# Order of the up-matmuls, one tensor for all experts' weights, and one load of the expert's number a tile

### What does this kernel compute?

```python
def step(prev_h, xw_t):                       # x @ Wx + b is done ahead
    next_h = jnp.tanh(xw_t + prev_h @ Wh)
    return (next_h, next_h)
x = x + hs
...
shared = jax.nn.silu(xf @ w1) * (xf @ w3) @ w2
s = jax.nn.sigmoid((jnp.concatenate([xf, tf], axis=-1) @ router_W).astype(jnp.float32))
_, topk_idx = jax.lax.top_k(s + router_bias, 2)            # of 8 experts
...
h = jax.nn.gelu(jnp.einsum('nc,ech->enh', xf, W1e), approximate=False)
y = jnp.einsum('enh,ehc->enc', h, W2e)
routed = jnp.einsum('ne,enc->nc', combine, y)
x = x + (shared + routed) / 3
```

### What does the change do?

The two weight tensors of the experts become one, `we`, in which an expert's four parts (first matrix high, low, second matrix high, low) lie side by side; the split of the weights at the start runs expert by expert. The up-matmuls of a tile go through output block, then inner block, then the three products, with the high weight used for both halves of the input in turn, and all of them wait for the low half of the input. Each output block is an accumulation group of its own. The expert's number is loaded once a tile.

```diff
-        we1 = sb("we1", [P, E * 2 * PART], f16)
-        we2 = sb("we2", [P, E * 2 * PART], f16)
+        we = sb("we", [P, E * 4 * PART], f16)
...
-                    task("act", ("xg hi", k), 0.6, ("T", k), ("U lo", k - 1) if k else None)
+                    task("act", ("xg hi", k), 0.6, ("T", k), ("U", k - 1) if k else None)
                     halves("xg lo", k, 0.42, ("xg hi", k))
-                    task("pe", ("U hi", k), 0.0565, ("xg hi", k), ("y", k - 1, 1) if k else None, count=JC * KC * HIGH)
-                    task("pe", ("U lo", k), 0.0565, ("U hi", k), ("xg lo", k, 1), count=JC * KC)
-                    task("act", ("gelu", k), 0.6, ("U lo", k))
+                    task("pe", ("U", k), 0.0565, ("xg lo", k, 1), ("y", k - 1, 1) if k else None, count=JC * KC * 3)
+                    task("act", ("gelu", k), 0.6, ("U", k))
...
-            w, r = divmod(g - SHARED_JOBS, 2 * E)
-            e, kp = divmod(r, 2)
+            e, r = divmod(g - SHARED_JOBS, 4)
+            w, kp = divmod(r, 2)
             return (W1e, W2e)[w][e, kp * 2 * P:(kp + 1) * 2 * P, :]
...
         def pe_tile_up(pe, t, e, lo, hi, o):
             for i in range(lo, hi):
-                tt, r = divmod(i, JC * KC)
-                j, k = divmod(r, KC)
-                q, u = THREE[tt]
+                j, r = divmod(i, KC * 3)
+                k, tt = divmod(r, 3)
+                q, u = ((0, 0), (0, 1), (1, 0))[tt]
                 if i == 0:
-                    pe.wait_ge(xg_hi, (t + 1).v())
-                if i == HIGH * JC * KC:
                     pe.wait_ge(xg_ready, ((t + 1) * 2).v())
-                mm = nc.tensor.matmul(o[:, j * P:(j + 1) * P], we1[:, ds(e + (q * PART + k * C + j * P), P)],
-                                      xgp[:, u, k, :], start=(i == 0), stop=(tt == 2 and k == KC - 1), skip_group_check=True)
+                mm = nc.tensor.matmul(o[:, j * P:(j + 1) * P], we[:, ds(e + (q * PART + k * C + j * P), P)],
+                                      xgp[:, u, k, :], start=(r == 0), stop=(r == KC * 3 - 1))
...
                 mm = nc.tensor.matmul(part(half, o), hidt[:, u, k, :],
-                                      we2[:, ds(e + (q * PART + k * C + half * (C // 2)), C // 2)],
+                                      we[:, ds(e + ((2 + q) * PART + k * C + half * (C // 2)), C // 2)],
...
-                    if what == "U hi":
+                    if what == "U":
                         if lo == 0 and (t0 + k).above(0):
                             pe.wait_ge(y_ready, ((t0 + k) * 2).v())
                         pe_tile_up(pe, t0 + k, e[k], lo, hi, tb)
-                    if what == "U lo":
-                        pe_tile_up(pe, t0 + k, e[k], JC * KC * HIGH + lo, JC * KC * HIGH + hi, tb)
-                        if hi == JC * KC:
-                            e2[k] = pe_expert(pe, t0 + k)
...
                     pe_tile_up(pe, t + (f + 1), e[f + 1], 0, JC * KC * 3, FLUSH_UP[(f + 1) % 2])
-                    e2[f + 1] = pe_expert(pe, t + (f + 1))
...
-            nc.vector.tensor_scalar(which[:, i:i + 1], tm2[:, :], -2.0 * PART, 2.0 * PART * E, ALU.mult, ALU.add)\
+            nc.vector.tensor_scalar(which[:, i:i + 1], tm2[:, :], -4.0 * PART, 4.0 * PART * E, ALU.mult, ALU.add)\
```

More of the change, by code:

```diff
@@ L525, in step_no @@
             return n * U + s
-        up_tmp = we2[:, 0:JS * 2 * 2 * KC * P].rearrange("p (j w q k c) -> p j w q k c", j=JS, w=2, q=2, k=KC)
-        down_tmp = we2[:, JS * 2 * 2 * KC * P:JS * 2 * 2 * KC * P + JS * 2 * C]\
-            .rearrange("p (j q c) -> p j q c", j=JS, q=2)
+        UP_TMP, DOWN_TMP, FIRST_TMP = (E - 3) * 4 * PART, (E - 3) * 4 * PART + JS * 4 * KC * P, E - 3
+        assert DOWN_TMP + JS * 2 * C <= E * 4 * PART
+        up_tmp = we[:, UP_TMP:DOWN_TMP].rearrange("p (j w q k c) -> p j w q k c", j=JS, w=2, q=2, k=KC)
+        down_tmp = we[:, DOWN_TMP:DOWN_TMP + JS * 2 * C].rearrange("p (j q c) -> p j q c", j=JS, q=2)
         SHARED_JOBS = 12
@@ L559, in piece_place @@
                 return down_tmp[:, (g - 8) * 2 + half, q, :]
[L560 to L563, removed]
+            e, r = divmod(g - SHARED_JOBS, 4)
+            w, kp = divmod(r, 2)
+            o = (4 * e + 2 * w + q) * PART + (2 * kp + half) * C
+            return we[:, o:o + C]
         def piece_source(i):
@@ L598, in parts_store @@
             sp.dma_start(scu.rearrange("j p n -> p j n"),
-                         we2[:, 0:JS * 4 * KC * P].rearrange("p (j n) -> p j n", j=JS)).then_inc(parts_out[0], 16)
+                         we[:, UP_TMP:DOWN_TMP].rearrange("p (j n) -> p j n", j=JS)).then_inc(parts_out[0], 16)
             sp.dma_start(scd.rearrange("j p n -> p j n"),
-                         we2[:, JS * 4 * KC * P:JS * 4 * KC * P + JS * 2 * C].rearrange("p (j n) -> p j n", j=JS))\
+                         we[:, DOWN_TMP:DOWN_TMP + JS * 2 * C].rearrange("p (j n) -> p j n", j=JS))\
               .then_inc(parts_out[1], 16)
@@ L975, in pe_expert @@
         def pe_expert(pe, t):
-            return pe.value_load(which[0:1, slot(t):slot(t) + 1], min_val=0, max_val=(E - 1) * 2 * PART)
+            return pe.value_load(which[0:1, slot(t):slot(t) + 1], min_val=0, max_val=(E - 1) * 4 * PART)
         def pe_tile_x(pe, t, lo, hi, o):
@@ L1017, in pe_unit @@
             m, t0 = n - 1, first_tile(n)
-            e, e2 = [None] * pl.tiles, [None] * pl.tiles
+            e = [None] * pl.tiles
             for s in range(U):
@@ L1032, in pe_unit @@
                         pe_tile_up(pe, t0 + k, e[k], lo, hi, tb)
-                    if what == "U lo":
-                        pe_tile_up(pe, t0 + k, e[k], JC * KC * HIGH + lo, JC * KC * HIGH + hi, tb)
-                        if hi == JC * KC:
-                            e2[k] = pe_expert(pe, t0 + k)
                     if what == "D hi":
-                        pe_tile_down(pe, t0 + k, e2[k], lo, hi, tb)
+                        pe_tile_down(pe, t0 + k, e[k], lo, hi, tb)
                     if what == "D lo":
-                        pe_tile_down(pe, t0 + k, e2[k], JC * 2 * HIGH + lo, JC * 2 * HIGH + hi, tb)
+                        pe_tile_down(pe, t0 + k, e[k], JC * 2 * HIGH + lo, JC * 2 * HIGH + hi, tb)
                     if what == "ROWS":
@@ L1081, in _ @@
             t = Num(FIRST[NU + 1])
-            e, e2 = [None] * FLUSH, [None] * FLUSH
+            e = [None] * FLUSH
             for f in range(-2, FLUSH):
@@ L1106, in _ @@
                         pe.wait_ge(y_ready, ((t + (f - 1)) * 2).v())
-                    pe_tile_down(pe, t + f, e2[f], 0, JC * 2 * 3, FLUSH_DOWN[f % 2])
+                    pe_tile_down(pe, t + f, e[f], 0, JC * 2 * 3, FLUSH_DOWN[f % 2])
         def act_step(act, n, s, seed=True):
@@ L1229, in act_split @@
                 act.wait_ge(staged[i // 2 % 2], 16 * (i // 4 + 1))
-            if i == 2 * SHARED_JOBS + 4 * E:
+            if i == 2 * SHARED_JOBS + 8 * FIRST_TMP:
                 act.wait_ge(parts_out[0], 16)
```

### What does the profiler show before the change?

The page is one execution under the profiler, slowest core; times in us unless marked ns, Lnnn a source line. Parts: engine busy times, 40 slices in busy tenths (PEclk is TensorE's granted clock), DMA queues, the critical chain, the costliest instruction groups (busy, mean ns, idle before and its releaser), DMA issues.

```text
span 3293.2 us, 200930 instructions
## 1 busy us (share of the span) xinstructions
PE 3080.4 (94%) x81456; PEld 2858.3 (87%) x81456; DVE 2010.2 (61%) x11277; ACT 1547.9 (47%) x11117; POOL 440.6 (13%) x443
## 2 busy tenths in 40 slices
PE   6798899999999999999999999999999999999886
PEld 5687889999989999999989998999999899999765
DVE  5566666666666666666666666666666566666532
ACT  5455555454445444544444454444444444444211
POOL 0000001101111111011111110111111111111232
PEclk7688989999999999999999999999999999999997
DMA  6743433333333333333333333333333333333310
GB/s 210 271 134 121 128 110 106 102 90 94 100 94 99 100 100 95 95 96 90 103 91 100 100 100 87 100 90 97 103 94 101 88 103 106 90 92 87 103 40 1
DMA packets 139631, 338.48 MB, mean 103 GB/s; under 512 B 25949, under 2 KB 25949, under 8 KB 138720
## 3 DMA queue, kind: packets, MB, share of 16 engines
q1 hardware_dynamic: 115456, 275.09, 28.8%
q0 software_dynamic: 23264, 50.52, 5.2%
HBM read 275.90 MB, written 60.63 MB: 102 GB/s over the span
## 4 chain that ended last, share of the span: by engine, by line
PE 85%; DVE 5%; issue 4%; ACT 3%; DMA 2%; DVEq 0%; SPq 0%; POOLq 0%; ACTq 0%
PE zb L841 24%; PE zb L849 23%; PE shared_up L947 11%; PE tile_up_and_down L996 10%; PE tile_up_and_down L1010 5%; PE shared_down L960 5%; PE inputs_and_routes L905 3%; ACT hp L1116 2%; DVE pre L1283 2%; PE inputs_and_routes L983 1%; DVE hp L1290 1%; PE inputs_and_routes L996 1%; DMA stream<-shared_up_parts 1%; DVE tile_room L1429 1%; DVE acc L1412 1%
## 5 line engine op out<-in xcount | busy, mean ns | idle before, releaser
L1116 ACT ACTIVATE hp<-pre 128x4 f16<-128x4 f32 x4096 | 824.0, 201 | 1544.7 <-DVE pre L1283 1543.4
L841 PE MATMUL zb<-hp,wh 128*128 128x32 f16 x32768 | 1158.6, 178 | 107.1 <-ACT hp L1116 79.8
L841 PEld LDWEIGHTS zb<-hp,wh 128*128 128x128 f16 x32768 | 1039.8, 97 | 200.1 <-ACT hp L1116 143.3
L849 PE MATMUL zb<-hp,wh 128*128 128x32 f16 x32768 | 1183.3, 177 | 23.1 <-issue 20.0
L849 PEld LDWEIGHTS zb<-hp,wh 128*128 128x128 f16 x32768 | 1012.1, 96 | 30.8 <-issue 24.2
L1283 DVE TENSOR_REDUCE pre<-zb 128x4 f32<-128x12 f32 x4096 | 678.9, 170 | 564.5 <-PE zb L849 468.8
L1290 DVE TENSOR_TENSOR hp<-hist,hp 128x4 f16<-128x4 f32 x4096 | 669.5, 164 | 548.4 <-ACT hist L1118 479.0
L1118 ACT ACTIVATE hist<-pre 128x4 f32<-128x4 f32 x4096 | 788.3, 193 | 0.0
L947 PE MATMUL shared_up<-x1p,stream 128*128 128x128 f16 x6144 | 463.8, 222 | 18.9 <-DMA stream<-shared_up_parts 12.8
L996 PE MATMUL tile_up_and_down<-tile_room,we 128*128 128x128 f16 x3456 | 375.2, 227 | 14.5 <-ACT tile_room L1181 11.1
L947 PEld LDWEIGHTS shared_up<-x1p,stream 128*128 128x128 f16 x6144 | 362.9, 99 | 24.1 <-DMA stream<-shared_up_parts 14.0
(11 more groups left out here) (132 smaller groups left out, 1946.0 us busy)
## 6 DMA issues: line engine op xcount, KB each, us to landing
stream<-shared_up_parts SPq DMA_DIRECT2D x256, 512.0 KB
stream<-shared_down_parts SPq DMA_DIRECT2D x256, 256.0 KB, 2.7
xn<-in_x SPq DMA_DIRECT2D x64, 128.0 KB
x_rows_all<-tile_room SPq DMA_DIRECT2D x4, 2048.0 KB, 10.2
tile_room<-in_L_cond_W1e SPq DMA_DIRECT2D x16, 512.0 KB, 4.3
out<-tile_room SPq DMA_DIRECT2D x4, 2048.0 KB, 11.4
x_rows_all<-acc SPq DMA_DIRECT2D x64, 128.0 KB, 2.5
out<-acc SPq DMA_DIRECT2D x64, 128.0 KB
```

The lines of the kernel that those rows point to most:

```text
L841: nc.tensor.matmul(zs[:, to, j, 0:REP * B], wpart(wh, 1, k, (H * to + j) * P, P), h[:, k:k + 1, 0, :, 0].to_broadcast([P, REP, B]), start= ...
L849: mm = nc.tensor.matmul(zs[:, to, j, B:B + REP * B], wpart(wh, 0, k, (H * to + j) * P, P), h[:, k:k + 1, :, :, 0].to_broadcast([P, REP // ...
L1116: nc.scalar.activation(hp[:, s % 2, k, 0, :, :], pre[:, k, :, :], ACT.Tanh, scale=1.0 / WS)\
```

### How fast was the old version?

| | before |
|---|---|
| median of 3 runs | 3291.55 us (3284.65 to 3292.9) |
| the profiled execution | 3294.97 us |
| its span | 3293.2 us |
| TensorE matmuls busy | 3080.4 us, 94% |
| TensorE weight loads busy | 2858.3 us, 87% (they overlap the matmuls) |
| VectorE busy | 2010.2 us, 61% |
| ScalarE busy | 1547.9 us, 47% |
| GpSimd busy | 440.6 us, 13% |
| granted TensorE clock, 520 to 3000 us | 0.97 to 0.98 of full speed |
| instructions | 200930 |

### What did the forecast say?

The prediction took TensorE to bound the kernel where the change acts, with 85% of the chain of waits: 3291.55 us, minus 23 for the dropped load, plus 3 for the later start, gives 3271 us, range 3220 to 3298.

### What happened to the run time?

Faster: a run takes 1.5% less time than it did.

| | before | changed |
|---|---|---|
| median | 3292.23 us (3284.65 to 3292.95, 4 runs) | 3243.6 us (3238.8 to 3245.62, 4 runs) |
| ratio, 95% interval | | 0.9851 [0.9838, 0.9865] |
| the profiled execution, its span | 3294.97, 3293.2 us | 3245.62, 3243.7 us |
| TensorE matmuls busy | 3080.4 us | 2992.2 us |
| granted TensorE clock over the span | 0.944 | 0.951 |

What follows compares the result with a forecast made beforehand.

Steps and rivals of the forecast that it cites:

- The step that failed: Up-matmuls: 32 address operations a tile, 46 ns each, stay in series with the weight loads in the new order, total unchanged.
- 115 us of register work that might hide: Up-matmuls, fast side: 2496 register operations of 46 ns could hide behind the repeated address's matmul; a small part given a chance.
- The load of the expert's number: Behind each tile's last up-matmul: dropping one of two loads saves 0.29 us, 23 us over 78 tiles; 37 if fully exposed.
- The late start: Up-matmuls wait for both halves of the low part, one or two steps later per tile; about 3 us, mostly last tiles.
- The feared case: Later start lengthens each tile's chain, plan leaves later steps empty: 40 us of waits against 23 gained, 3308 us; slower 0.18.

### Why was the prediction wrong in size?

**Direction and bounds.** It forecast 21 us faster, in a range of 3220 to 3298 us; 48.6 us faster was measured. The direction, and TensorE as what bounds the kernel between the recurrent steps, were right.

**The step that failed: "I expect them in series with the weight loads again; the cost moves ..., total unchanged".** This was said of the 32 register operations a tile that compute the addresses of the expert's weights. Their number and length did stay (2496 of 46 ns, before and after). Their cost did not. In the old order 32 matmuls in a row each needed a new address, which the sequencer delivers every 124 ns while the array needs 55, and then came 16 that needed none and gave nothing back. Spread, two in every three, they leave the third matmul time to pass inside the sequencer's 124 ns: the stretches of ten matmuls take 0.77 us at the median in place of 1.09, and the intervals from one up-matmul to the next fell by 69.5 us over the span. An estimate from the same figures (16 matmuls of 55 ns in 78 tiles) gives 69. The time gained is less. With the order alone put back the kernel went from a ratio of 0.985 (0.982 in a second set of runs) to 0.997, 39 to 48 us; where the rest is lost again was not traced down. The forecast had even named this, 115 us of register work that might hide, and gave it only a small part of a chance. The trace of before held the test: the records of single instructions show that the sequencer, and not the array, sets the pace in the first pass.

**The load of the expert's number: 23 us forecast.** It was read from one place in the old order, 0.29 us. With the load put back into the changed kernel it costs 34 to 43 us; with the old order as well, 15 us. So 23 was too small for the kernel as it now is and too large for the one it was read from. One place is a poor sample: what a load costs depends on what stands around it.

**The late start: 3 us forecast, 5 measured, and that they are near is in part luck.** With order and second load both put back, the ratio is 1.0016 [1.0006, 1.0027]; that is the late start with its plan and the single tensor, which no run parts. The forecast charged most of its 3 us to the last tiles, where no recurrence runs. There the waits in front of the up product grew by 18 us (25.4 to 43.2), since two pieces of VectorE work stand in the chain where one of ScalarE stood. In the stretch with recurrence, time was gained that the forecast had not counted: 20 fewer steps without filler, 12 us less from such steps to the next (112.9 to 101.2). In the changed kernel, where the up product of a last tile is also 1.1 us shorter, the stretch behind the last recurrent step grew by only 6 us, from 214.7 to 220.7.

**The plan.** The feared case, in which the later start packs the static plan tighter and leaves later steps empty, was priced at 40 us and did not come: steps without filler became fewer, 204 in place of 224.

**The cause of the measured outcome** is that the up product of a tile was bound by TensorE's sequencer and not by its array, and the change relieves the sequencer twice. It spreads the matmuls that need no new address among those that do: 20 us by itself with two loads, 39 to 48 us with one. And it drops half of the loads of the number: 15 us in the old order, 34 to 43 in the new. Taken from the kernel before in turn: 5 us lost by the late start, 20 us gained by the order, 34 to 43 by the load, 49 to 58 in all, and 48.6 measured. These parts are differences between the same ratios, so that they add up tests nothing; what bears the cause is that each part put back by itself makes the kernel slower by more than its interval, and that with fixed addresses in the up product, no register operations at all, another 47 to 56 us went. That a block of weights is used for both halves one right after the other has no part in it: with the low weight's matmul put between them the ratio is 0.9857 [0.9834, 0.9881].

### What carries over to other kernels?

Where addresses come from a register, look at the sequencer's own records beside the matmuls: if the distance between two register operations is longer than a matmul, the order should spread the instructions that need no new address, and gains that the count of operations does not show are to be had. An instruction that only the sequencer executes costs what the sequencer's lead over the array does not cover at that place, so its price is a property of the place and changes when the order around it does. And a start that is made to wait for a second part costs little where other filler stands ready; in a loop that has none, it shows (18 us over the last tiles here).

### What did the runs show of the hardware?

- A new register address costs TensorE 124 ns from one register operation to the next (46 ns of it the operation itself, 95 from its start to the start of the weight load), and matmuls without a new address in between don't lengthen that. Against it stand 55 ns from one 128x128 matmul to the next and 25 ns for the recurrent ones of 32 columns where no address is computed. The Trainium skill, "TensorE: Matmul & The Clock Gate", section "Wait — 56ns, not 53.3ns?", gives 55 to 56 ns for a 128-column matmul start to start at full clock, and 25 ns as the least however few the columns; the traces agree with both, and matmuls with computed addresses lie above them.
- Fixed addresses in the up-matmuls of the changed kernel brought another 47 to 56 us, about as much as the new order had gained (39 to 48).
- A load of a register from SBUF took 0.30 us, and 0.47 with the register work and the check behind it. It lost TensorE 0.43 us at a place where the sequencer had no lead.
